# Stacking the 64-row remainder of a split-float down projection onto 128 partitions

## The edit

The 64 rows of the remainder are stacked. On the side of the hidden values, partitions 0 to 63 of the last unit hold the low part and 64 to 127 the high part, in one tile. On the side of the weights, one tile holds high over low and another zeros over high. Two passes on 128 rows then give low x high + high x low, and high x high. The weights' last 64 rows stand twice in the input, so the last piece loaded has 128 partitions; ScalarE rounds its two halves in two operations, and GpSimd clears 64 x 512 elements once.

```diff
@@ -1366,8 +1366,7 @@
             hi, lo = (w[:, u:u + 2].rearrange("p u n -> p (u n)") for w in (self.dn_hi, self.dn_lo))
             out.append((hi, lo, every, 2 * D, w_down[u * P:(u + 2) * P].rearrange("(u p) n -> p u n", u=2)))
         for u in (4, 5):
-            rows = S_ROWS[u]
-            out.append((self.dn_hi[rows, u], self.dn_lo[rows, u], rows, D, w_down[u * P:min((u + 1) * P, DS)]))
+            out.append((self.dn_hi[:, u], self.dn_lo[:, u], every, D, w_down[u * P:(u + 1) * P]))
         return out
 
     def load_part(self, sp, k):
@@ -1380,14 +1379,19 @@
         sp.dma_start(dst, src).then_inc(self.part_loaded[k % 2], 16)
 
     def round_part(self, act, k):
-        hi, _, rows, cols, _ = self.parts[k]
+        hi, lo, rows, cols, _ = self.parts[k]
         act.wait_ge(self.part_loaded[k % 2], 16 * (k // 2) + 16)
+        if k == S_PARTS - 1:
+            act.activation(lo[0:HALF], self.w_part[0:HALF, k % 2, 0:cols], ACT.Copy)
+            hi, rows = hi[HALF:P], slice(HALF, P)
         act.activation(hi, self.w_part[rows, k % 2, 0:cols], ACT.Copy).then_inc(self.part_hi_done, 1)
 
     def rest_part(self, queue, k):
         hi, lo, rows, cols, _ = self.parts[k]
         queue.wait_ge(self.part_hi_done, k + 1)
         queue.wait_ge(self.part_lo_done, k)
+        if k == S_PARTS - 1:
+            hi, lo, rows = hi[HALF:P], lo[HALF:P], slice(HALF, P)
         queue.tensor_tensor(lo, self.w_part[rows, k % 2, 0:cols], hi.bitcast(F32), ALU.subtract).then_inc(self.part_lo_done, 1)
 
     def block(self, sb, psum):
@@ -1468,7 +1472,8 @@
     def rest(self, dve, n, u):
         rows = S_ROWS[u]
         dve.wait_ge(self.h_hi_done, self.U * n + u + 1)
-        dve.tensor_tensor(self.h_lo[rows, u], self.hf[rows, u % 2], self.h_hi[rows, u].bitcast(F32), ALU.subtract)\
+        into = self.h_hi[0:HALF, u] if u == self.U - 1 else self.h_lo[rows, u]
+        dve.tensor_tensor(into, self.hf[rows, u % 2], self.h_hi[rows, u].bitcast(F32), ALU.subtract)\
             .then_inc(self.h_lo_done, 1)
 
     def up(self, dve, n, u):
@@ -1477,12 +1482,14 @@
 
     def down(self, pe, n, t):
         pe.wait_ge(self.out_free, TILES * n + t + 1)
-        for u, rows in enumerate(S_ROWS):
+        out, tokens, last = self.ps_out[:, t % 2], slice(t * P, (t + 1) * P), self.U - 1
+        for u in range(last):
             pe.wait_ge(self.h_lo_done, self.U * n + u + 1)
-            mm = three_pass(pe, self.ps_out[:, t % 2], self.h_hi[rows, u, t * P:(t + 1) * P],
-                            self.h_lo[rows, u, t * P:(t + 1) * P], self.dn_hi[rows, u], self.dn_lo[rows, u],
-                            u == 0, u == self.U - 1)
-        mm.then_inc(self.out_done, 1)
+            three_pass(pe, out, self.h_hi[:, u, tokens], self.h_lo[:, u, tokens], self.dn_hi[:, u], self.dn_lo[:, u],
+                       u == 0, False)
+        pe.wait_ge(self.h_lo_done, self.U * n + self.U)
+        pe.matmul(out, self.h_hi[:, last, tokens], self.dn_lo[:, last], start=False, stop=False)
+        pe.matmul(out, self.h_hi[:, last, tokens], self.dn_hi[:, last], start=False, stop=True).then_inc(self.out_done, 1)
 
     def add(self, dve, res, n, t):
         dve.wait_ge(self.out_done, TILES * n + t + 1)
@@ -1586,7 +1593,7 @@
         placed = sem("placed")
         step = sem("step")
 
-        CONSTS = 8
+        CONSTS = 9
 
         SPLIT = 3
         PARTS_AT = {(1, 1): SPLIT, (2, 1): SPLIT + 1, (3, 3): SPLIT + 2}
@@ -1614,6 +1621,7 @@
         @block.gpsimd
         def _(pool):
             pool.memset(w_hi_lo[:].bitcast(F32), 0.0).then_inc(consts, 1)
+            pool.memset(shared.dn_hi[0:HALF, S_UNITS - 1].bitcast(F32), 0.0).then_inc(consts, 1)
             pool.wait_ge(var_done, 1)
             pool.tensor_tensor(ln.rstd[:], ln.var[:], ln.power[:], ALU.pow).then_inc(rstd_done, 1)
             shared.rest_part(pool, SPLIT)
@@ -1621,7 +1629,7 @@
             pool.memset(ones[:], 1.0).then_inc(consts, 1)
             pool.memset(keep[:], 1.0).then_inc(consts, 1)
             pool.memset(unit[:], 1.0).then_inc(consts, 1)
-            pool.wait_ge(consts, 5)
+            pool.wait_ge(consts, 6)
             pool.affine_select(out=before[:], in_=before[:], compare_op=ALU.is_gt, fill=0.0, base=0,
                                pattern=[[1, P]], channel_multiplier=-1).then_inc(consts, 1)
             pool.memset(keep[:, :, 0:1], 0.0).then_inc(consts, 1)
@@ -2705,7 +2713,7 @@
         "we_gate_up": gate_up("ffn_We_gate", "ffn_We_up", DE),
         "we_down": get("ffn_We_down"),
         "ws_gate_up": shared_gate_up(),
-        "ws_down": get("ffn_Ws_down"),
+        "ws_down": np.concatenate([get("ffn_Ws_down"), get("ffn_Ws_down")[DS - HALF:]]),
     }
     return {k: np.ascontiguousarray(v) for k, v in out.items()}
 
```

## The computation

```python
# x: 2048 tokens x 512;  Ws_gate, Ws_up: 512 x 704;  Ws_down: 704 x 512
shared = jax.nn.silu(x @ Ws_gate) * (x @ Ws_up) @ Ws_down
```

## Where the time went without the edit

| What | Value |
| --- | --- |
| Median of three runs | 1069.53 us (1067.64 to 1072.2) |
| Span of the profiled execution | 1071.8 us |
| PE busy, share of the span | 95% |
| PEld / DVE / ACT / POOL busy | 80% / 62% / 42% / 24% |
| Routing stage, passes of `down` | 605.9 to 630.5 us |
| Combining stage, first and last pass of `down` | 948.6 and 1065.3 us |
| Passes of `down` on 64 rows | 3 x 4 in routing, 3 x 12 in combining |
| PE busy in 20 us slices from 930 to 1050 us | 20.00 us in each |
| Granted TensorE clock, 930 to 1066 us | 1.00 |
| Granted TensorE clock, 612 to 614 / 614 to 621 us | 0.50 / 0.67 |
| DVE, last group: 8 weighing operations, then first add | from 1050.21 us, add at 1055.76 us |
| PE, last group: first pass of tile 2 | 1056.51 us |
| PE, first loop group: first pass of tile 2 | 958.45 us |
| PE waits for an add, combining stage | 0.3 us, once |
| DVE, end: 3 normalizing operations, then add of tile 3 | from 1064.43 us, add at 1065.81 us |

### Profiler output for the unedited kernel

The page is one execution under the profiler, slowest core; times in us unless marked ns, Lnnn a source line. Parts: engine busy times, 40 slices in busy tenths (PEclk is TensorE's granted clock), DMA queues, the critical chain, the costliest instruction groups (busy, mean ns, idle before and its releaser), DMA issues. The chain is left out here.

```text
span 1071.8 us, 18099 instructions
## 1 busy us (share of the span) xinstructions
PE 1015.0 (95%) x6368; PEld 857.6 (80%) x6368; DVE 669.3 (62%) x1515; ACT 453.9 (42%) x802; POOL 260.9 (24%) x361
## 2 busy tenths in 40 slices
PE   7899999999979999999879989999999999999997
PEld 5688888888768888887757768889898988778785
DVE  4837556378276677776576827777776775253576
ACT  5523414146135445454543226566656664221110
POOL 4510110104043233333511012312221220503040
PEclk9999999999987999999998989999999999899999
DMA  5503022023787687876721246788788872705042
GB/s 163 190 1 118 0 83 123 0 79 108 197 222 181 190 232 217 235 210 178 265 82 35 82 157 228 252 267 278 245 265 268 259 254 93 228 28 193 3 159 77
DMA packets 87183, 172.66 MB, mean 161 GB/s; under 512 B 8112, under 2 KB 36016, under 8 KB 85328
## 3 DMA queue, kind: packets, MB, share of 16 engines
q1 hardware_dynamic: 81008, 150.08, 45.4%
q0 software_dynamic: 6112, 21.76, 6.1%
HBM read 130.92 MB, written 37.49 MB: 157 GB/s over the span
## 5 line engine op out<-in xcount | busy, mean ns | idle before, releaser
L45 PE MATMUL a_ps_proj<-region_a_rounded,arena 128*128 128x512 f32 x272 | 107.8, 396 | 10.4 <-DVE region_a_rounded L369 6.4
L45 PE MATMUL e_ps_h<-e_x_lo,e_gu_hi 128*128 128x256 f32 (+1 forms) x384 | 110.6, 288 | 3.4 <-DVE e_x_lo L2181 1.3
L962 DVE CUSTOM_DVE_ANT_0 b_dump<-b_ps_s,b_mask 128x128 f32<-128x128 f32 (+1 forms) x256 | 80.3, 353 | 48.2 <-PE b_ps_s L1157 45.0
L46 PE MATMUL e_ps_h<-e_x_hi,e_gu_lo 128*128 128x256 f32 (+1 forms) x384 | 107.4, 280 | 0.0
L47 PE MATMUL e_ps_h<-e_x_hi,e_gu_hi 128*128 128x256 f32 (+1 forms) x384 | 107.4, 280 | 0.0
L47 PE MATMUL a_ps_proj<-region_a_rounded,arena 128*128 128x512 f32 x272 | 106.6, 392 | 0.0
L46 PE MATMUL a_ps_proj<-region_a_rounded,arena 128*128 128x512 f32 x272 | 106.6, 392 | 0.0
L388 DVE SCALAR_TENSOR_TENSOR f_region_b<-a_ps_proj,a_taps,f_region_b 128x510 f32<-128x510 f32 (+2 forms) x96 | 71.6, 746 | 41.7 <-ACT f_region_b L328 39.4
L2187 DVE TENSOR_TENSOR e_gu_lo<-f_region_a,e_gu_hi 128x704 fp32r<-128x704 f32 x92 | 81.4, 886 | 17.1 <-ACT e_gu_hi L2093 16.5
L848 ACT ACTIVATE b_pt<-b_ps_x 128x384 f32<-128x384 f32 x128 | 61.9, 488 | 61.0 <-PE b_ps_x L1181 60.7
L2093 ACT ACTIVATE e_gu_hi<-f_region_a 128x704 fp32r<-128x704 f32 x92 | 72.0, 785 | 31.3 <-PEq L1498 20.2
(11 more groups left out here) (406 smaller groups left out, 2677.2 us busy)
## 6 DMA issues: line engine op xcount, KB each, us to landing
f_region_a<-we_gate_up SPq DMA_DIRECT2D x88, 352.0 KB, 6.2
qk_split<-arena SPq DMA_DIRECT2D x24, 512.0 KB, 5.4
y_slots<-f_region_b SPq DMA_DIRECT2D x16, 512.0 KB, 4.2
f_x_next<-x SPq DMA_DIRECT2D x6, 1024.0 KB, 6.9
b_sk<-qk_split SPq DMA_DIRECT2D x24, 256.0 KB, 4.3
b_sq<-qk_split SPq DMA_DIRECT2D x24, 256.0 KB, 5.8
f_region_a<-we_down SPq DMA_DIRECT2D x12, 512.0 KB, 6.7
f_region_b<-we_down SPq DMA_DIRECT2D x11, 512.0 KB
```

The lines of the kernel that those rows point to most:

```text
L45: pe.matmul(out, a_hi, b_lo, start=first, stop=False)
L46: pe.matmul(out, a_lo, b_hi, start=False, stop=False)
L962: ins = dve.tensor_tensor_reduce(dump[:, n % 2, cols], ps_s[:, n % 2, cols], mask[:, cols], -1.0, 3e38, ALU.add, ALU.min, peak[:, u, k, i: ...
```

## Timing with the edit

About level: a run takes 0.45% less time than it did.

| Kernel | Median us | Ratio to before | 95% interval |
| --- | --- | --- | --- |
| before | 1069.53 | 1 | |
| stacked remainder | 1063.89 | 0.9955 | 0.9937 to 0.9972 |

0.45% of 1069.5 us is 4.8 us (the interval gives 3.0 to 6.7 us). The medians are of 15 runs of each kernel; the ratio is not their quotient, which is 0.9947 (5.6 us) and lies within the interval.

What follows compares the result with a forecast made beforehand. PE was taken to bound the kernel wherever `down` runs, except where a tile waits for an add. Loop groups 2.5, last group 0.5 and routing 2.0 sum to 5.0 us saved, so 1064.5 us, range 1061.5 to 1067.5.

Steps and rivals of the forecast that it cites:

- Per tile it took 0.62 us: Remainder in `down`: a stretch of 1.54 us becomes four pitches of 0.23 us, 0.92 us; 16 x 0.62 = 9.9 us if all counted.
- the savings of tiles 0 and 1: Combining, loop groups: they become a wait for VectorE's add; only tiles 2 and 3 give, 1.2 us, 2.5 us for both groups.
- it counted tile 2 alone: Combining, last group: tile 2 already waits, tile 3's add follows three normalizing operations; only tile 2's saving counts, 0.5 us.
- For routing it said 2.0 us: Routing stage: tile 0 and tiles 1 to 3 together save 2.0 us, if the first expert starts earlier by as much.
- the term of tile 0: Routing: its remainder takes 1.57 us at half clock; two passes at 0.43 to 0.59 us each save 0.6 us.
- the other three tiles: Routing, tiles 1 to 3: the stacked remainder saves some 0.5 us each.
- The way to a slower kernel: ScalarE's and VectorE's extra or crossed-partition work delays the routing chain, say 8 us against 5, ending at 1073 us; slower: chance 0.04.

## Afterwards

### Why the prediction was right

The main cause of the measured gain, 4.8 us (ratio 0.9955, 0.9937 to 0.9972), is that one of three passes and the changes between the 64-row and the 128-row shape of the array are gone, 0.63 us for each of 16 tiles, of which only some reach the end. The prediction named 1064.5 us; 1063.89 us was measured. That these lie only 0.6 us apart is in part luck, since the interval leaves some 1.9 us on either side. On which side of half a per cent the gain falls is not settled either: the ratio says 0.45%, the medians 0.53%. The steps below are what the traces bear out.

- Per tile it took 0.62 us from the distances of starts: one pitch of 0.23 us, and 0.39 us around the 64-row passes. The stretch that held them went from 1.54 to 0.91 us. With a third pass kept, but on full rows, it was 1.13 us: 0.41 us belong to the change of shape, 0.22 us to the pass (medians 1066.49 us with the third full pass, 1063.89 us without). Whoever had priced the change by the pass alone (16 x 0.23 = 3.7 us, a good part of it swallowed by the wait) would have missed the larger half. The Trainium skill, "TensorEngine Tiling (Array Packing)", section "Key Properties", says that changing the tiling mode drains TensorE. The trace fits it, with 0.31 and 0.34 us in place of 0.23 us going in, and the same coming out; it shows the longer distances and not their reason.
- It said that the savings of tiles 0 and 1 turn into a wait for VectorE's add of tile 0. They did: PE's waits for it went from 0.3 to 3.2 us, and a loop group gave 1.3 us (49.74 to 48.43 us; 1.2 predicted), not 2.5 us. With that add moved between the halves of the weighing, the waits were gone, a group gave the full 2.5 us, and the kernel took 1058.38 us, 0.9897 of before. So the lost half was held by the place of this add in VectorE's order.
- In the last group it counted tile 2 alone, 0.5 us, since the normalizing of tiles 0 to 2 holds the add of tile 3. It gave 0.48 us, 17.71 against 17.23 us from the last product of hidden values to the last add.
- For routing it said 2.0 us, where its own terms, 0.6 us for tile 0 and 0.5 us for each of tiles 1 to 3, add up to 2.1 us. Two kernels that ran this stage at full clock, one stacked in routing alone and one in combining alone, differ there by 2.06 us (12.94 and 15.00 us). Within this sum the term of tile 0, 0.6 us, was sized at half clock: it is 0.55 us there (1.57 against 1.02 us), but 0.32 us at full clock (0.88 against 0.56 us), and the other three tiles give (2.06 - 0.32) / 3 = 0.58 us each on average, not 0.5 us. So two terms were off, with opposite signs, and their sum came out right by luck.
- The way to a slower kernel, that the write across partitions or the extra rounding delays routing by 8 us, did not come about. PE's wait for the last split stayed at 1.14 to 1.15 us, and the last piece of weights was split 29.3 us after the first hidden pass in both kernels.

What the traces show of the change, 2.06 + 2.66 + 0.48 = 5.2 us, lies within the 3.0 to 6.7 us of the measured ratio. The pair of profiled executions shows 7.7 us, half as much again: 0.3 us of it lie ahead of routing's first hidden pass, 0.6 us after routing in stretches where nothing is changed, and about 1.5 us come from a shorter half-clock stretch. Kernels with and without 64-row passes in routing ran there at full clock throughout, so the 64-row passes do not bring the half clock about; whether they prolong it once it has begun stays open.

### What to carry to other kernels

Price a matmul by the distance to the next start and look one pass to either side of an odd shape: here the changes of shape cost more than the pass that was saved. A split-float remainder of at most 64 rows fits with its low part on one full array, in two passes. Then follow the gain to the next hand-over: where two banks tie PE to another engine's program, time saved ahead of the hand-over is lost until that engine's order is changed too. And measure a change of half a per cent by the period of an inner loop: it repeated within 0.05 us (48.43 and 48.39 us stacked), while the experts' stage in between, which no edit touches, took from 314.6 to 318.3 us over six profiled executions.

### What the hardware showed that was not expected

The clock after the same wait differs from one execution to the next. In routing PE waits 1.0 to 1.1 us twice within 4 us, in every kernel. Then the profiled execution before ran at half clock (a pitch of 0.43 us, the lower of the two levels, 1.2 GHz) until 618.5 us, 6.4 us long; the stacked kernel and the one with the early add fell too, for 3.2 us; the other three stayed at full clock throughout, one with 64-row passes there and two without. The falls come in company: the same three executions that fell here had run at a granted clock of 0.50 from 572 to 575 us as well, and the three that stayed up here had 1.00 there. The Trainium skill, "TensorE: Matmul & The Clock Gate", Part 1, says of the slow matmuls at a kernel's start that the same kernel measures 6, 11 or 14 of them from run to run. The traces agree in kind, in the midst of a kernel: 14 longer pitches before, 7 in the stacked kernel and in the one with the early add, none in the three others.

Runs of one and the same kernel spread as well: those of the stacked kernel over 1058.46 to 1067.05 us. Their mean granted clocks go along with the times: 0.982 and 0.983 in the two fastest, 0.975 and 0.978 in the two slowest (correlation -0.92 over 15 runs). Whether the clock is the cause no run shows. It does not account for the gain: the 29 runs of the kernel before and the 15 of the stacked one both average 0.979.
